# Counting edges by one-hot matmuls: one-hots in tensors of their own, loop state in registers, steps from a band's first tile, bounds of twelve bands per load

**Profile.** How to read it: one execution, slowest core, us unless ns; L and a number is a source line. 1 busy time by engine, 2 the same in 40 slices (tenths; PEclk the granted TensorE clock), 3 DMA queues, 4 the chain that set the end, 5 groups by cost and what they waited for, 6 DMA issues and landing times. The chain is left out here.

```text
span 4334.3 us, 55240 instructions
## 1 busy us (share of the span) xinstructions
PE 2343.2 (54%) x16316; PEld 1662.6 (38%) x16317; DVE 1720.3 (40%) x3427; ACT 572.5 (13%) x938; POOL 1592.7 (37%) x1595
## 2 busy tenths in 40 slices
PE   4766666899999799411222222224334455444455
PEld 1111111799999677311222222223122333232333
DVE  6777777733333632311111111113233444443446
ACT  0111222400000400000000000001011111111111
POOL 0000000000000000267766767771656666666661
PEclk9677777799999799755555555555566667666666
DMA  0000000000000000222222222221222222222220
GB/s 22 0 0 0 0 0 0 3 2 2 2 2 1 4 1 1 61 62 62 72 67 66 72 69 71 71 60 31 84 68 76 76 77 77 76 76 76 75 77 17
DMA packets 107974, 179.54 MB, mean 41 GB/s; under 512 B 41074, under 2 KB 69287, under 8 KB 107785
## 3 DMA queue, kind: packets, MB, share of 16 engines
q0 software_dynamic: 62720, 115.71, 9.9%
q1 hardware_dynamic: 45065, 61.19, 4.6%
HBM read 171.98 MB, written 4.80 MB: 41 GB/s over the span
## 5 line engine op out<-in xcount | busy, mean ns | idle before, releaser
L999 POOL DMA_INDIRECT gate_rows<-first_rows,gate_src_i x784 | 777.2, 991 | 441.0 <-issue 232.6
L781 POOL DMA_INDIRECT msg_rows<-h_rows,msg_src_i x784 | 790.7, 1009 | 345.3 <-issue 234.3
L869 PE MATMUL msg_sums<-msg_onehot,msg_rows 128*96 128x64 f32 x1584 | 276.5, 369 | 880.6 <-DVE msg_onehot L828 589.6
L771 POOL IOTA msg_iota<- 128x3189 f32 x1 | 2.8, 2800 | 1787.8 <-POOLq L582 1787.8
L869 PEld LDWEIGHTS msg_sums<-msg_onehot,msg_rows 128*96 128x96 f32 x1584 | 260.8, 277 | 896.3 <-issue 896.3
L374 PE MATMUL cnt_sums<-dense_work 128*128 x1096 | 441.1, 495 | 206.1 <-DVE dense_work L323 155.8
L514 PE MATMUL hop_sums<-dense_work,dense_counts 125*128 125x192 f16 x6250 | 523.8, 248 | 17.1 <-DVE dense_t L476 9.3
L514 PEld LDWEIGHTS hop_sums<-dense_work,dense_counts 125*128 125x128 f16 x6250 | 520.7, 99 | 20.1 <-DVE dense_t L476 10.1
L1205 PE MATMUL gate_sums<-gate_onehot,gate_passed 128*97 128x64 f32 x1584 | 217.4, 299 | 496.7 <-DVE gate_onehot L1110 340.9
L1194 PE MATMUL gate_sums<-gate_we,gate_edge 128*128 128x256 f32 (+1 forms) x784 | 386.2, 622 | 166.2 <-issue 140.9
L1074 DVE TENSOR_TENSOR gate_rows<-gate_rows,gate_sums 128x1536 f32<-128x1536 f32 x98 | 171.7, 1752 | 667.3 <-remote 579.8
(11 more groups left out here) (221 smaller groups left out, 2049.8 us busy)
## 6 DMA issues: line engine op xcount, KB each, us to landing
msg_edge<-edges SPq DMA_DIRECT2D x98, 384.0 KB
msg_rows<-h_rows,msg_src_i POOLq DMA_INDIRECT x784
gate_edge<-edges SPq DMA_DIRECT2D x98, 128.0 KB
gate_rows<-first_rows,gate_src_i POOLq DMA_INDIRECT x784
first_rows<-gate_first SPq DMA_DIRECT2D x6, 375.0 KB
all_x<-x SPq DMA_DIRECT2D x1, 1171.9 KB
h_rows<-all_h SPq DMA_DIRECT2D x1, 1171.9 KB
out<-all_x SPq DMA_DIRECT2D x2, 375.0 KB
```

Source lines behind the costliest of these rows:

```text
L781: nc.gpsimd.indirect_dma_start(out=rows[:, r, k, :], out_offset=None, in_=table, in_offset=bass.IndirectOffsetOnAxis(ap=src_i[:, at:at + 1 ...
L869: last = nc.tensor.matmul(sums[0:D, 0, 0:SPAN], rows[:, group % RING, k, :], onehot[:, k, :], start=(k == 0), stop=(k == GT - 1))
L999: nc.gpsimd.indirect_dma_start(out=rows[:, r, k, :], out_offset=None, in_=table, in_offset=bass.IndirectOffsetOnAxis(ap=src_i[:, at:at + 1 ...
```

**Timings so far.**

| what | value |
|---|---|
| profiled execution, its own time | 4336.06 us |
| span in the profile | 4334.3 us |
| from 42 to 782 us of the span (the loop of the count stage): VectorE busy | 545.04 us |
| the same: TensorE matmul busy | 493.32 us |
| the same: ScalarE busy | 141.66 us |
| granted TensorE clock in 100 to 200 us | 0.62 |
| granted TensorE clock in 600 to 700 us | 0.78 |

**Computes.**

```python
src = jax.random.randint(jax.random.fold_in(_gk, 2), (100000,), 0, 3125, jnp.int32)
dst = jnp.minimum((3125 * jax.random.uniform(jax.random.fold_in(_gk, 3), (100000,)) ** 2.0).astype(jnp.int32), 99999)
_o = jnp.argsort(dst, stable=True)
src = src[_o]
dst = dst[_o]
...
edge_index = jnp.stack([src, dst])
h = jnp.maximum(_layernorm(x, axis=-1), 0.0)
x = x + _L0_gnn_ref(h, edge_index)
...
def spmm(feat):
    msg = feat[col] * w[:, None]
    return jax.ops.segment_sum(msg, row, num_segments=n)
for _ in range(K):
    out = spmm(out) * BETA + h * ALPHA
```

**Modification.** Three things are done in the count stage. The tables are made from single tiles instead of pairs, and a band's steps begin at its first tile, wherever it lies, so its steps are half its number of tiles, rounded up; the codes and low parts get two more columns, for a second tile past the end. The loop's state (slot, tile, band, turn) lies in registers that are moved on inside the loop, on VectorE ahead of the last one-hot; the one-hots lie in three tensors of their own, and one register with the slot's offset addresses them all. The loops are unrolled over twelve bands, and twelve bands' bounds are loaded at once (25 values on VectorE, 13 on TensorE and ScalarE; before 9 and 5).

```diff
 WB = 4
+WG = 12
 ROUND = 12582912.0
-WROW = 12
+WROW = 28
...
-        hot = work[:, 0:4 * BANK].rearrange("p (a i c) -> p a i c", a=2, i=2)
-        near = work[:, 4 * BANK:4 * BANK + 512].rearrange("p (a c) -> p a c", a=2)
+        hot = [m.sb(f"hot{i}", [EP, 2 * BANK], F16) for i in range(2)]
+        near = m.sb("near", [EP, 2 * BANK], F16)
         iota = work[:, 5 * BANK:5 * BANK + WIN * NT]
         pairs2 = work[:, 6 * BANK:6 * BANK + 256].rearrange("p (c i) -> p c i", i=2)
-        src_n = work[:, 6 * BANK + 256:6 * BANK + 256 + ET]
         zeros = work[:, 8 * BANK + 16:9 * BANK + 16]
-        key = m.sb("key", [EP, ET], F32)
+        key = m.sb("key", [EP, ET + 2], F32)
+        src_n = m.sb("src_n", [EP, ET + 2], F16)
         start_at = m.sb("start_at", [EP, NW], F32)
-        wins = m.sb("wins", [1, (NW // WB + 1) * WROW], I32)
+        wins = m.sb("wins", [1, (NW // WG + 1) * WROW], I32)
         ones = m.sb("ones", [NP, 1], F16)
...
-        pmin = low[:NG, 2048:2052]
-        pmax = low[:NG, 2052:2056]
-        pair_no = low[:NG, 2110:2114]
+        tmin = low[:NG, 2048:2048 + GT]
+        tmax = low[:NG, 2064:2064 + GT]
+        tile_no = low[:NG, 2110:2110 + GT]
...
         span = low[:, 3600:3606].rearrange("p (a c) -> p a c", a=2)
-        in_lo = low[:NG, 4000:4000 + 4 * NW].rearrange("p (j c) -> p j c", c=4)
-        in_hi = low[:NG, 5000:5000 + 4 * NW].rearrange("p (j c) -> p j c", c=4)
+        in_lo = low[:NG, 10000:10000 + GT * NW].rearrange("p (j c) -> p j c", c=GT)
+        in_hi = low[:NG, 12000:12000 + GT * NW].rearrange("p (j c) -> p j c", c=GT)
...
 
-        def windows(of, i, n=WB, lows=False):
+        def slot_parts(of, at):
+
+            slot = within(nc, of.snap(at), BANK)
+            return slot, [hot[i][:, bass.ds(slot, WIN * NT)] for i in range(2)], near[:, bass.ds(slot, 256)]
+
+        def windows(of, i, n=WG, lows=False):
...
-            with act.Fori(0, NW // WB) as i:
+            with act.Fori(0, NW // WG) as i:
                 bounds, _ = windows(mybir.EngineType.Activation, i)
-                for b in range(WB):
-                    empty(i * WB + b, b, WIN, bounds[b + 1])
-            bounds, _ = windows(mybir.EngineType.Activation, NW // WB, NW % WB)
-            for b in range(NW % WB):
-                w = NW - NW % WB + b
-                empty(w, b, min(WIN, N - w * WIN), bounds[b + 1])
+                for j in range(WG):
+                    empty(i * WG + j, j % WB, WIN, bounds[j + 1])
+            bounds, _ = windows(mybir.EngineType.Activation, NW // WG, NW % WG)
+            for j in range(NW % WG):
+                w = NW - NW % WG + j
+                empty(w, j % WB, min(WIN, N - w * WIN), bounds[j + 1])
...
-            by_pair = groups_f.rearrange("p (c e) -> p c e", c=4)
-            link(nc.vector.tensor_reduce(pmin, by_pair, AX, ALU.min))
-            link(nc.vector.tensor_reduce(pmax, by_pair, AX, ALU.max))
-
-            wide = [NG, NW, 4]
-            mins = pmin.unsqueeze(1).to_broadcast(wide)
-            maxs = pmax.unsqueeze(1).to_broadcast(wide)
-            link(nc.vector.tensor_tensor(in_lo, mins, spread(last, 4), ALU.is_le))
-            link(nc.vector.tensor_tensor(in_hi, maxs, spread(first, 4), ALU.is_ge))
+            by_tile = groups_f.rearrange("p (c e) -> p c e", c=GT)
+            link(nc.vector.tensor_reduce(tmin, by_tile, AX, ALU.min))
+            link(nc.vector.tensor_reduce(tmax, by_tile, AX, ALU.max))
+
+            wide = [NG, NW, GT]
+            mins = tmin.unsqueeze(1).to_broadcast(wide)
+            maxs = tmax.unsqueeze(1).to_broadcast(wide)
+            link(nc.vector.tensor_tensor(in_lo, mins, spread(last, GT), ALU.is_le))
+            link(nc.vector.tensor_tensor(in_hi, maxs, spread(first, GT), ALU.is_ge))
             link(nc.vector.tensor_tensor(in_lo, in_lo, in_hi, ALU.mult))
             link(nc.vector.tensor_copy(in_hi, in_lo))
 
-            link(nc.vector.tensor_scalar(pair_no, pair_no, 1.0, None, ALU.add))
-            numbers = pair_no.unsqueeze(1).to_broadcast(wide)
+            link(nc.vector.tensor_scalar(tile_no, tile_no, 1.0, None, ALU.add))
+            numbers = tile_no.unsqueeze(1).to_broadcast(wide)
             link(nc.vector.tensor_tensor(in_hi, in_hi, numbers, ALU.mult))
-            link(nc.vector.tensor_scalar(pair_no, pair_no, -(FAR + 1.0), None, ALU.add))
+            link(nc.vector.tensor_scalar(tile_no, tile_no, -(FAR + 1.0), None, ALU.add))
             link(nc.vector.tensor_tensor(in_lo, in_lo, numbers, ALU.mult))
             link(nc.vector.tensor_reduce(lo_part, in_lo, AX, ALU.min))
             nc.vector.tensor_reduce(hi_part, in_hi, AX, ALU.max).then_inc(parts, 1)
 
-            link(nc.vector.tensor_reduce(lowest, pmin, AX, ALU.min))
-            link(nc.vector.tensor_reduce(highest, pmax, AX, ALU.max))
+            link(nc.vector.tensor_reduce(lowest, tmin, AX, ALU.min))
+            link(nc.vector.tensor_reduce(highest, tmax, AX, ALU.max))
             link(nc.vector.tensor_tensor(strides, highest, lowest, ALU.subtract))
...
-            link(nc.vector.scalar_tensor_tensor(out=src_n, in0=high, scalar=-float(NP), in1=src_f,
+            link(nc.vector.scalar_tensor_tensor(out=src_n[:, 0:ET], in0=high, scalar=-float(NP), in1=src_f,
                                                 op0=ALU.mult, op1=ALU.add))
-            link(nc.vector.tensor_copy(key[:, :], dst_i))
-            link(nc.vector.scalar_tensor_tensor(out=key[:, :], in0=key[:, :], scalar=float(NT), in1=high,
+            codes = key[:, 0:ET]
+            link(nc.vector.tensor_copy(codes, dst_i))
+            link(nc.vector.scalar_tensor_tensor(out=codes, in0=codes, scalar=float(NT), in1=high,
                                                 op0=ALU.mult, op1=ALU.add))
+            link(nc.vector.memset(key[:, ET:ET + 2], -FAR))
+            link(nc.vector.memset(src_n[:, ET:ET + 2], 0.0))
             link(nc.vector.memset(ones[:, :], 1.0))
...
+
+                link(nc.vector.tensor_scalar(row[:, 1:2], row[:, 1:2], 0.5, 0.25, ALU.mult, ALU.add))
+                link(nc.vector.tensor_scalar(row[:, 1:2], row[:, 1:2], ROUND, -ROUND, ALU.add, ALU.add))
             dve.sem_inc(spans, 1)
             dve.wait_ge(rows, 1)
             table = wins[:, :].rearrange("a (w k) -> a w k", k=WROW)
-            whole, left = NW // WB, NW % WB
+            whole, left = NW // WG, NW % WG
             got = wins_ps[0:1, 0:NW + 1]
             low_of = wins_ps[0:1, 160:160 + NW]
-            for k in range(WB + 1):
+            for k in range(WG + 1):
                 nc.vector.tensor_copy(table[:, 0:whole, k:k + 1],
-                                      got[:, k:k + 1 + WB * (whole - 1)][:, ::WB].unsqueeze(2))
...
@@ -312,26 +324,37 @@
             nc.vector.memset(g["counts"][:, :].rearrange("p (t w) -> p t w", w=CW)[:, :, N:CW], 0.0).then_inc(tables, 1)
             dve.wait_ge(tables, 1)
 
+            at, tile, band, upto, turn = (dve.alloc_register(k) for k in ("at", "tile", "band", "upto", "turn"))
+            dve.reg_mov(at, 0)
+            dve.reg_mov(turn, 1)
+
             def compare(w, begin, end, lo):
-                with dve.Fori(begin, end) as s:
-                    tile = within(nc, (s + lo - begin) * 2, ET - 2)
-                    dve.wait_ge(used, s + 1)
-                    nc.vector.tensor_tensor(
-                        near[:, bass.ds(s & 1, 1), :].rearrange("p a (c i) -> p (a c) i", i=2), pairs2,
-                        src_n[:, bass.ds(tile, 2)].unsqueeze(1).to_broadcast([EP, 128, 2]), ALU.is_equal)
-                    for i in range(2):
-                        nc.vector.tensor_scalar(
-                            hot[:, bass.ds(s & 1, 1), i, 0:WIN * NT].rearrange("p a c -> p (a c)"), iota,
-                            key[:, bass.ds(tile + i, 1)], start_at[:, bass.ds(w, 1)],
-                            ALU.subtract, ALU.is_equal).then_inc(ready[i], 1)
-
-            with dve.Fori(0, NW // WB) as i:
+                dve.reg_mov(tile, lo)
+                dve.reg_mov(band, w)
+                dve.reg_mov(upto, end)
+                with dve.Fori(begin, upto):
+                    dve.wait_ge(used, turn)
+                    slot, hots, nears = slot_parts(dve, at)
+                    now = within(nc, dve.snap(tile), ET - 1)
+                    low = src_n[:, bass.ds(now, 2)].unsqueeze(1).to_broadcast([EP, 128, 2])
+                    nc.vector.tensor_tensor(nears.rearrange("p (c i) -> p c i", i=2), pairs2, low, ALU.is_equal)
+                    base = start_at[:, bass.ds(within(nc, dve.snap(band), NW - 1), 1)]
+                    nc.vector.tensor_scalar(hots[0], iota, key[:, 0:ET][:, bass.ds(now, 1)], base,
+                                            ALU.subtract, ALU.is_equal).then_inc(ready[0], 1)
+                    code = key[:, 1:ET + 1][:, bass.ds(now, 1)]
+                    dve.reg_add(turn, turn, 1)
+                    dve.reg_mov(tile, now + 2)
```

(63 more changed lines are left out.)

**Outcome.** The kernel now needs 3.7% less time.

The changed kernel took 4179.54 us (median of 9 runs, 4157.69 to 4192.22), against 4334.34 us for the kernel before on the same chips (10 runs, 4329.94 to 4349.45). The ratio is 0.9631, with a 95% interval of 0.9611 to 0.9651: 155 us less, where 88 us were forecast and the range ended at 4210 us. The profiled execution took 4187.6 us.

What follows compares the result with a forecast made beforehand. VectorE was taken to pace the count stage, with TensorE as a floor: 505 steps at 1.18 us, 596 us, with loads and moves 645 us, 95 us less; tables add 7 us, net 88 us, so 4246 us, range 4210 to 4290 us.

Steps and rivals of the forecast that it cites:

- The direction and the place: Count stage, first 782 us of the span, paced by VectorE: what it saves, the end saves; faster by over 0.2%, chance 0.94.
- the size of the idle that is left: VectorE's idle per step in the count stage: from 0.25 us down to 0.12 to 0.18 us, part hidden under the last one-hot.
- The shorter step: Count loop, a step inside a band: less idle, but held by TensorE, 1.18 us instead of 1.25; 35 us less.
- The floor that TensorE was to set: Count stage: at the lower clock TensorE needs 0.99 us a pair plus a clearing matmul per band, holding VectorE near 1.15 to 1.2 us.
- The steps saved: Count stage: bands begun at their first tile save about 43 of 548 steps, leaving 505; 54 us less.
- The loads: Loads of bounds in the count stage: thirteen of 25 values at about 2.8 us each, 37 us instead of 61.
- The cost at a band's start: Count loop, first steps of bands: register moves at each band's start add 12 us.
- The tables: Tables ahead of the count loop: seven operations of about 0.81 us double in size; with small ones, about 7 us added.
- The strongest counter-case: Count loop: thirteen rounds each wait over 8 us for instructions, or register moves lengthen idle over 0.2 us; about 4350 us; slower 0.04.

Runs made afterwards that it cites:

- the kept register work: The changed kernel with four more register instructions in a step ahead of VectorE's last one-hot, their result used behind the loop; 4392.87 us, ratio 1.0122.

**Why the prediction was wrong.**

**The direction and the place were right.** The count stage stands ahead of everything, VectorE paced it, and what the loop gained or lost, the kernel did: with VectorE's loop state worked out from the loop's index again, the loop grew by 95 us and the kernel by 95.5 us.

**The main cause of the gain is VectorE's shorter stream of register instructions.** Of the 169 us by which the loop shrank, 119 us come from a step inside a band that takes 1.00 instead of 1.24 us; a band's first step, which now takes 1.21 us, gives 29 us back, and 30 slower steps inside bands 7 us. The trace has ten register instructions in a step before and six after, each 0.04 to 0.2 us long, with 0.03 us or more between them; the next one starts some 0.2 us after the start of the loop's branch. Putting the ten back on VectorE alone gave 1.25 us a step and 4275.0 us, with every other part of the change in place. Adding one to the six, by putting the one-hots back into the shared tensor, gave 1.10 us a step and 4233.0 us; adding four gave 1.43 us a step and 4392.9 us. VectorE's own operations weren't the pace: with aligned pairs all small one-hots took 0.29 us instead of half of them 0.43 us, and the step stayed at 0.98 to 1.01 us.

The Trainium skill's page "Perfetto Trace Analysis", section "Sequencer Loop", says that an engine's sequencer reads its instructions one after another, pushes those for the engine into a queue, and executes control instructions itself. The trace agrees: VectorE's register instructions come one at a time, also while a one-hot runs (0.44 to 0.71 us into a step, a one-hot that runs from 0.34 to 0.75 us).

**The step that failed is the size of the idle that is left.** The prediction took the 0.23 to 0.27 us of idle a step for register work that lies behind the last one-hot, let part of it hide under that one-hot, and kept 0.12 to 0.18 us. The idle was only where a stream longer than VectorE's own work happened to show. It went to nothing inside a band when the whole stream had shrunk to about 1 us, hardly more than VectorE's own three operations take (0.98 us a step with the long small one-hot). With the three updates moved behind the last one-hot the kernel took 4148.4 us, 31 us less than ahead of it and not 50 to 100 us more, because one instruction fewer was left. The shorter step, this idle together with the floor of the next paragraph, was put at 35 us, and measured 119.

**The floor that TensorE was to set hardly came into play.** The prediction held a step at 1.15 to 1.2 us, because at the lower clock TensorE needs 0.99 us for a pair and clears a bank once a band. The mechanism is real: in a burst of the lower clock (granted clock 0.51 in 157 to 164 us) eight matmuls took 3.94 us back to back, VectorE had to wait for them, and its steps took 1.07 and 1.13 us. But only 15% of the loop's matmuls had the lower clock's length, against 55% before, and VectorE waited for TensorE in 25 of 500 steps, 2.4 us in all. The prediction applied this floor to the whole loop.

**The faster clock isn't the main cause, though the full gain may have needed it.** Before the change 125 steps inside bands at the full clock and 162 at the lower one took 1.23 us alike, and with register work added VectorE's step grew to 1.43 us although TensorE was always done at least 0.55 us early. So the clock isn't what made VectorE's step shorter. But by an estimate from these rows, 500 pairs of 0.98 us and 157 clearings of 0.49 us would have filled 567 us at the lower clock, as long as the whole measured loop, and no run shows how far the gain would then have gone. Why the clock rose wasn't settled. The runs show only that it went with the step: the shorter the step, the fewer matmuls at the lower clock, from all of them at 1.43 us to 11% at 0.94 to 0.98 us.

**The steps saved were right, and nearly all of their value is real.** 505 were forecast and 500 came. In the account with the old step's 1.24 us this is 59 us; with aligned pairs put back into the changed kernel, 48 steps cost 48 us of loop and the kernel took 4235.7 us, 56 us more. The loads were right too: the load instruction took some 0.84 us for nine values on VectorE and 1.85 us for 25, and the thirteen loads in the loop cost 26 us less than the thirty-nine. (The forecast set 37 us of whole idle against 61 us of idle beyond the usual; counted alike it is some 34 us against 61, 3 us more.)

**The cost at a band's start was too small.** It was put at 12 us and measured 29: three more register instructions for tile, band and end, 0.2 us, and nothing hides them once the stream is the limit. Another 7 us went into 30 slower steps inside bands, which the prediction didn't have. Of these, 24 lie in one of the twelve copies of the loop, which took 1.22 to 1.24 us a step in every round, for a reason that wasn't looked for; most of the others waited for TensorE.

**The tables were right:** their operations grew from 0.81 to 1.46 us, and the first step came 7.0 us later.

**The strongest counter-case didn't happen.** Neither twelve unrolled bands nor the register moves made the kernel slower: a load's idle was 2.62 to 2.77 us (1.33 us for the last), close to the 2.8 us forecast, and not 8 us more.

**What to carry to other kernels.**

Where a loop on one engine shows a constant small idle whose releaser is the engine's own issue, count the register instructions of a turn in the trace, branch included: if they stand end to end, their lengths and the gaps between them are the turn's time, and shortening the stream pays in full until the engine's own work, or another engine that it waits for, is longer. Keep state in registers, start addresses at a tensor's base so that one offset serves several operands, put updates where they join another register instruction, and look whether added test work is in the trace before you read its result. Moving such work under a running operation gains nothing when the stream is the limit.

**What the runs showed of the hardware that was not expected.**

- One register operation more in an instruction is cheap, one instruction more is not: a fused one took 0.05 to 0.2 us and a single one 0.04 us, but each instruction adds about 0.03 us beside its length. From six to seven instructions the step grew by 0.10 us.
- A taken branch of VectorE's loop took 0.05 to 0.06 us, and the next instruction started some 0.2 us behind the branch's start.
- The small one-hot takes 0.29 us when its first tile is even and 0.42 to 0.43 us when it is odd. With aligned pairs all 548 took 0.29 us; with bands from their first tile 244 of 500 did. The Trainium skill's page "VectorE: DVE Perf Modes", section "Mode 2×_1P — pack two bf16 into one 32-bit read", says that two results a cycle need 16-bit data with a step of one that start on 4 bytes; an odd tile's value starts 2 bytes beyond, and the trace agrees in direction. It cost no time in the changed kernel, since the register stream is longer. With five register instructions it begins to count: 0.98 us a step instead of 0.94.
- TensorE's clock in the loop follows the step's length. By the length of the matmuls (0.60 us at the lower clock, 0.38 us at the full one, by themselves) the lower clock's share was 100% with steps of 1.43 us, 55 to 57% with 1.23 to 1.25 us, 25% with 1.10 us, 14 to 16% with 1.00 us and 11% with 0.94 to 0.98 us. The column of the granted clock shows 1.00 where the trace has no record of the clock: up to 85 us before the change, 58 us after it, and through the whole loop with the kept register work.
- The place of a loop in the program can cost time. In the changed kernel the copy for the tenth of twelve bands took 1.23 us a step in all thirteen rounds, where the others took 1.00; with the one-hots in the shared tensor it was the ninth copy (1.33 to 1.36 against 1.10 us), with the kept register work the seventh (1.66 to 1.68 against 1.43). It cost the changed kernel some 6 us. The data don't explain it, since the copy moved with the program; what does wasn't looked for.
